# Attention in units of two chunks, unrolled groups, and weights loaded a stage ahead

## The diff under test

Two chunks form a unit (13 units a group, the last of one chunk). ScalarE still makes its exponentials one chunk at a time, but into a tile for the unit; VectorE takes the maximum of the unit in place and makes the product of the unit in one operation each, and TensorE waits once for a unit. The tiles for exponentials and products have two slots of a unit; ScalarE's slot now comes free with the product, not with the maximum. The maxima for the next group lie in the first 9 units, and seven of the first group's share come before its first unit. The groups are unrolled instead of looped. The first group's counts and the second group's masks are loaded by the projection stage. The weights of aggregations and projections are loaded in the stage ahead or earlier, and a projection's products of its weights with the vectors of q and k are made there too (in the second GCN aggregation and in the MLP).

```diff
+class Own:
...
+    def load(self, sp):
+        for tile, src in zip(self.into, self.src):
+            sp.dma_start(tile[:], src).then_inc(self.s_w, 16)
...
+class Projection:
...
+    def load(self, sp):
+        sp.dma_start(self.wt[:, :, 0:D], self.w.rearrange("(h p) n -> p h n", h=2)).then_inc(self.s_w, 16)
+        sp.dma_start(self.wqk[:, 0, :], row_bcast(self.wq, 128, D)).then_inc(self.s_w, 16)
+        sp.dma_start(self.wqk[:, 1, :], row_bcast(self.wk, 128, D)).then_inc(self.s_w, 16)
...
+    def fold(self, dve):
+        wt, wqk, prod, base = self.wt, self.wqk, self.prod, self.base
+        dve.wait_ge(self.s_w, 16 * self.loads)
+        for v in range(2):
+            for h in range(2):
+                dve.tensor_tensor(prod[:, v, h, :], wt[:, h, 0:D], wqk[:, v, :], ALU.mult)
+        dve.drain()
+        for v in range(2):
+            dve.tensor_reduce(wt[:, :, D + v], prod[:, v], AX.X, ALU.add)
+        if self.bias is None:
+            dve.memset(base[:], 0.0)
+        else:
+            dve.drain()
+            for v in range(2):
+                dve.tensor_tensor(prod[0:P, v, 0, :], self.brow[:], wqk[0:P, v, :], ALU.mult)
+            dve.drain()
+            dve.tensor_reduce(base[:], prod[0:P, :, 0, :], AX.X, ALU.add)
+            dve.drain()
+            dve.tensor_tensor(base[:], base[:], self.bqk[:], ALU.add)
+        dve.drain()
...
-                sp.dma_start(wt[:], w.rearrange("(h p) n -> p h n", h=2)).then_inc(s_w, 16)
-                sp.dma_start(brow[:], row_bcast(bias, P, D)).then_inc(s_w, 16)
-                if gin:
-                    sp.dma_start(rb1row[:], row_bcast(rb1, P, D)).then_inc(s_w, 16)
-                    sp.dma_start(eps1[:], row_bcast(eps, P, 1)).then_inc(s_w, 16)
+                for projection in then:
+                    projection.load(sp)
...
+                for projection in then:
+                    projection.fold(dve)
                 with dve.Fori(1, NG) as it:
...
+        self.counts = sb_of(nc, ctx)(f"{name}_counts", [128, GB, N], F16)
+        self.s_cnt = [sem_of(nc, ctx)(f"{name}_cnt{n}") for n in range(NG)]
...
-                sp.dma_start(wt[:, :, 0:D], w.rearrange("(h p) n -> p h n", h=2)).then_inc(s_w, 16)
-                sp.dma_start(wqk[:, 0, :], row_bcast(wq, 128, D)).then_inc(s_w, 16)
-                sp.dma_start(wqk[:, 1, :], row_bcast(wk, 128, D)).then_inc(s_w, 16)
-                if bias is not None:
-                    sp.dma_start(brow[:], row_bcast(bias, P, D)).then_inc(s_w, 16)
-                if bq is not None:
-                    sp.dma_start(bqk[:, 0:1], row_bcast(bq, P, 1)).then_inc(s_w, 16)
-                    sp.dma_start(bqk[:, 1:2], row_bcast(bk, P, 1)).then_inc(s_w, 16)
                 for n in range(NG):
                     sp.dma_start(mx.masks[:, n], piece(k.m_dram, 0, n)).then_inc(mx.s_mask[n], 16)
+                for n in range(NG):
+                    sp.dma_start(mx.counts[:, :, n * GB * P:(n + 1) * GB * P], piece(k.a_dram, 0, n)).then_inc(mx.s_cnt[n], 16)
+                for n in range(NG):
+                    sp.wait_ge(mx.s_max, GB * (n + 1) + 1)
...
-                pe.wait_ge(s_wt, 1)
...
-                dve.memset(k.h[:, :, D:D + 1], 1.0)
+                dve.memset(mx.qmax[:], -BIG)
+                dve.drain().then_inc(mx.s_max, 1)
                 if norm:
                     norm_factors(dve, k, s_var, s_root)
-                dve.wait_ge(s_w, 16 * loads)
-                for v in range(2):
-                    for h in range(2):
-                        dve.tensor_tensor(prod[:, v, h, :], wt[:, h, 0:D], wqk[:, v, :], ALU.mult)
-                dve.drain()
-                for v in range(2):
-                    dve.tensor_reduce(wt[:, :, D + v], prod[:, v], AX.X, ALU.add)
-                dve.drain().then_inc(s_wt, 1)
-                if norm:
                     dve.scalar_tensor_tensor(shift[:], k.mean[:], -1.0, k.rstd[:], ALU.mult, ALU.mult)
...
                 def step(s, i, it=None):
...
-                dve.memset(mx.qmax[:], -BIG)
-                dve.drain().then_inc(mx.s_max, 1)
                 for i in range(GB):
                     step(i, i)
+                dve.memset(k.h[:, :, D:D + 1], 1.0)
...
-    E_SLOTS, P_SLOTS = 2, 3
+    UNITS = (NB + 1) // 2
+    AHEAD, LEAD = 9, 7
...
-        e = sb("e", [P, E_SLOTS + 1, 2, GW], F32)
-        x = sb("x", [P, 2, GB, P], F32)
-        p = sb("p", [P, P_SLOTS + 1, GB, P], F32)
+        e = sb("e", [P, 2, 2, 2 * GW], F32)
+        p = sb("p", [P, 2, GB, 2 * P], F32)
...
-        def e_slot(c):
-            return c % E_SLOTS if c < NB - 1 else E_SLOTS
-        def p_slot(c):
-            return c % P_SLOTS if c < NB - 1 else P_SLOTS
-        def maxima(c):
-            return range(NB * c // AHEAD, NB * (c + 1) // AHEAD) if c < AHEAD else ()
-        def groups(eng, body):
-            body(0, True, False)
-            with eng.Fori(1, NG - 1) as g:
-                body(g, False, False)
-            body(NG - 1, False, True)
+        def unit(u):
+            return range(2 * u, min(2 * u + 2, NB))
+        def at_unit(g, u):
+            return (g * UNITS + u) % 2
+        def counts_of(u):
+            return counts[0:P, :, 2 * u * P:(2 * u + len(unit(u))) * P]
+        def of_unit(tile, u):
+            return tile[:, 0:GB * len(unit(u)) * P].rearrange("p (j n) -> p j n", j=GB)
+        def maxima(g, u):
+            first = LEAD if g == 0 else 0
+            left = NB - first
+            return range(first + left * u // AHEAD, first + left * (u + 1) // AHEAD) if u < AHEAD else ()
+        def groups(body):
+            for g in range(NG):
+                body(g, g == 0, g == NG - 1)
...
-                for n in range(NG):
-                    sp.dma_start(counts[:, n], piece(k.a_dram, 0, n)).then_inc(s_cnt[n], 16)
-                for n in range(NG):
-                    sp.dma_start(masks[:, n], piece(k.m_dram, 1, n)).then_inc(s_mask[n], 16)
                 def body(g, last_mask):
                     for n in range(NG):
                         if not last_mask:
...
+                        sp.wait_ge(s_p, g * UNITS + (GB * (n + 1) + 1) // 2)
+                        sp.dma_start(counts[:, :, n * GB * P:(n + 1) * GB * P], piece(k.a_dram, g + 1, n)).then_inc(s_cnt[n], 16)
...
-                        if not (first and c < E_SLOTS):
-                            act.wait_ge(s_x, g * NB + (c - E_SLOTS + 1))
-                        m = e_slot(c)
-                        act.activation(e[:, m, 0, :], rrow[:, 0].rearrange("p j n -> p (j n)"), ACT.Exp,
-                                       bias=k.q[:, c:c + 1])
-                        act.activation(e[:, m, 1, :], rrow[:, 1].rearrange("p j n -> p (j n)"), ACT.Exp,
+                        u = c // 2
+                        if c % 2 == 0 and g * UNITS + u >= 2:
+                            act.wait_ge(s_p, g * UNITS + (u - 1))
+                        m = at_unit(g, u)
+                        part = slice(c % 2 * P, (c % 2 + 1) * P)
...
                 def body(g, first, last):
-                    for c in range(NB):
-                        dve.wait_ge(s_e, g * NB + (c + 1))
-                        m = e_slot(c)
-                        if c == 0 and not first:
-                            dve.wait_ge(s_p, g * NB)
-                        if c >= 2:
-                            dve.wait_ge(s_p, g * NB + (c - 1))
-                        dve.tensor_tensor(x[:, c % 2].rearrange("p j n -> p (j n)"), e[:, m, 0, :], e[:, m, 1, :],
-                                          ALU.max).then_inc(s_x, 1)
+                    for u in range(UNITS):
+                        many = len(unit(u))
+                        done = g * UNITS + u
+                        dve.wait_ge(s_e, g * NB + (unit(u)[-1] + 1))
+                        m = at_unit(g, u)
+                        x = e[:, m, 0, 0:many * GW]
+                        dve.tensor_tensor(x, x, e[:, m, 1, 0:many * GW], ALU.max).then_inc(s_x, 1)
                         if not last:
-                            for n in maxima(c):
+                            for n in maxima(g, u):
                                 greatest(g + 1, n)
-                        if c % GB == 0:
-                            dve.wait_ge(s_cnt[c // GB], g * 16 + 16)
-                        if not (first and c < P_SLOTS):
-                            dve.wait_ge(s_pv, g * NB + (c - P_SLOTS + 1))
-                        if c == 1 and not first:
+                        for c in unit(u):
+                            if c % GB == 0:
+                                dve.wait_ge(s_cnt[c // GB], g * 16 + 16)
+                        if done >= 2:
+                            dve.wait_ge(s_pv, done - 1)
+                        if u == 1 and not first:
                             take(g - 1)
-                        dve.wait_ge(s_x, g * NB + (c + 1))
-                        dve.scalar_tensor_tensor(p[:, p_slot(c)], x[:, c % 2], 1.0, chunk(counts, c), ALU.min,
```

(158 more changed lines are left out.)

21 lines of the change are left out of this document (2 added, 19 removed).

## The program it belongs to

```python
h = x @ Wv + bv
q = h @ wq + bq
k = h @ wk + bk
e = q[src] + k[dst]
c = jnp.where(e > 0, e, NEG_SLOPE * e)
m = jax.ops.segment_max(c, dst, num_segments=n)
ex = jnp.exp(c - m[dst])
s = jax.ops.segment_sum(ex, dst, num_segments=n)
attn = ex / s[dst]
msg = h[src] * attn[:, None]
out = jax.ops.segment_sum(msg, dst, num_segments=n)
```

## Baseline

| what | measured |
| --- | --- |
| time, median of 3 runs (lowest to highest) | 3477.25 us (3476.47 to 3478.52) |
| profiled execution: its own time / its span | 3476.9 us / 3475.2 us |
| busy over the span: PE, PEld, DVE, ACT | 87%, 69%, 73%, 40% |
| first attention, middle groups, 1725 to 1790 us: PE, DVE, ACT busy of 65 us | 57.84, 61.99, 37.59 |
| first attention, last group, 1860 to 1925 us: PE, DVE, ACT busy of 65 us | 63.75, 48.81, 40.71 |
| second GCN aggregation: PE idle before its first product, ended by the DMA of the bias | 6.0 us |

### Profiler output for the unedited kernel

The page is one execution under the profiler, slowest core; times in us unless marked ns, Lnnn a source line. Parts: engine busy times, 40 slices in busy tenths (PEclk is TensorE's granted clock), DMA queues, the critical chain, the costliest instruction groups (busy, mean ns, idle before and its releaser), DMA issues. The chain is left out here.

```text
span 3475.2 us, 70545 instructions
## 1 busy us (share of the span) xinstructions
PE 3016.4 (87%) x23266; PEld 2387.2 (69%) x23267; DVE 2525.6 (73%) x4932; ACT 1374.4 (40%) x2721; POOL 72.3 (2%) x91
## 2 busy tenths in 40 slices
PE   3999999999959999977889697999995899878885
PEld 3999998888836565645767465676663677656664
DVE  4999999999922222248998444777776899679995
ACT  1333333333310000015556212666664566545553
POOL 0000000000000000000000000100000000000000
PEclk9999999999979999988999898999997899989997
DMA  1112222232333333324331452100001542144311
GB/s 60 35 45 72 72 72 91 91 103 97 106 135 120 108 119 114 120 72 157 121 101 37 135 166 79 19 0 0 0 0 55 184 123 90 48 144 128 112 55 37
DMA packets 188113, 297.63 MB, mean 86 GB/s; under 512 B 27024, under 2 KB 166535, under 8 KB 188040
## 3 DMA queue, kind: packets, MB, share of 16 engines
q1 hardware_dynamic: 179640, 253.53, 23.7%
q0 software_dynamic: 8400, 43.21, 3.3%
HBM read 248.73 MB, written 47.96 MB: 85 GB/s over the span
## 5 line engine op out<-in xcount | busy, mean ns | idle before, releaser
L1267 PE MATMUL ps<-h_att,t_p 125*125 125x257 f32 x3750 | 858.3, 387 | 101.0 <-DVE t_p L1224 82.0
L1267 PEld LDWEIGHTS ps<-h_att,t_p 125*125 125x125 f32 x3750 | 687.6, 189 | 263.9 <-DVE t_p L1224 144.3
L445 PE MATMUL ps<-dst_hot,src_hot 125*128 125x125 f16 x11150 | 653.4, 218 | 1.0
L445 PEld LDWEIGHTS ps<-dst_hot,src_hot 125*128 125x128 f16 x11150 | 633.5, 97 | 15.6 <-DVE src_hot L335 12.5
L335 DVE TENSOR_SCALAR src_hot<-src_iota,src_f 125x3200 f16<-125x3200 f16 x446 | 466.8, 1047 | 0.0
L1121 ACT ACTIVATE t_e<-t_rrow,q 125x625 f32<-125x625 f32 x375 | 306.0, 816 | 345.7 <-DVE t_x L1212 338.6
L385 ACT ACTIVATE r_hi<-ps 125x512 f16<-125x512 f32 x223 | 134.7, 604 | 532.2 <-PE ps L427 532.2
L1224 DVE SCALAR_TENSOR_TENSOR t_p<-t_x,t_counts 125x625 f32<-125x625 f32 x375 | 302.1, 806 | 37.9 <-PE ps L1267 26.2
L1212 DVE TENSOR_TENSOR t_x<-t_e 125x625 f32<-125x625 f32 x375 | 301.2, 803 | 37.3 <-ACT t_e L1123 33.3
L660 PE MATMUL ps<-parts_a,a_ring 125*125 125x512 f16 x1250 | 282.6, 383 | 47.9 <-DMA g_bias<-in_L_gnn_b 47.9
L1123 ACT ACTIVATE t_e<-t_rrow,q_slope 125x625 f32<-125x625 f32 x375 | 300.6, 802 | 0.0
(11 more groups left out here) (237 smaller groups left out, 4042.6 us busy)
## 6 DMA issues: line engine op xcount, KB each, us to landing
a_ring<-a_dram SPq DMA_DIRECT2D x100, 781.2 KB, 4.4
m_masks<-m_dram SPq DMA_DIRECT2D x75, 781.2 KB, 6.2
t_counts<-a_dram SPq DMA_DIRECT2D x75, 781.2 KB, 4.6
ea<-in_eaT SPq DMA_DIRECT2D x224, 125.0 KB, 2.1
a_dram<-a_out POOLq DMA_DIRECT2D x25, 781.2 KB, 4.0
m_dram<-m_out POOLq DMA_DIRECT2D x25, 781.2 KB, 3.7
gi_staged<-in_L_gnn_w SPq DMA_DIRECT2D x10, 512.0 KB, 6.2
xs<-in_x SPq DMA_DIRECT2D x1, 3125.0 KB
```

The lines of the kernel that those rows point to most:

```text
L445: mm = pe.matmul(chunk(c), src_hot[:, i, c, :], dst_hot[:, i, :], start=False, stop=False, skip_group_check=True)
L1267: mm = pe.matmul(k.ps[0:P, j, 0:D + 1], p[:, p_slot(c), j, :], k.h[:, c, :], start=(c == 0), stop=(c == NB - 1))
```

## Timing with the edit

New time over old: 1.0043, so close to no change.

The change made the kernel slower: 3492.97 us (3491.3 to 3494.48, 6 runs) against 3477.88 us before, a ratio of 1.0043 (95% interval 1.003 to 1.0056). The prediction was 3404 us. The profiled execution before has a span of 3475.2 us, the one after of 3489.7 us; "first limits" is VectorE's first reading of the transposed maxima in an attention, "last division" its last reading of the divisor.

What follows compares the result with a forecast made beforehand. VectorE bounds attention groups with maxima left, TensorE the last group; small loads and short VectorE chains bound openings. 25 + 26 + 12 + 10 = 73 us, so 3404 us; range: another 40 us gained to about 3 us lost at each group change.

Steps and rivals of the forecast that it cites:

- Joining chunks, less the coarser hand-over: 1 us a group net: Attention groups: joining's saving, mostly given back by waits at group changes; unrolling included, about 10 us over 9 to 12 groups.
- 22 us of gain: Three attentions: 12 us from the seven maxima ahead and about 10 us from joined chunks, net of the coarser hand-over.
- The prediction's way to slower: Each of 12 group changes costs 9 us more, accumulators freeing a unit later: 108 us outweigh the gains; slower had 0.08.
- Joining chunks saves some 3.7 us a group at most: VectorE in attention groups: about 1,453 ns for a joined 1,250 elements, against 1,609 for two operations of 625.
- Weights a stage ahead: 25 us for the projections, 26 us for the aggregations: Stage openings: three projections lose weight loads and products; four aggregations lose weight waits, 7.6 us in one, about 6 each elsewhere.
- the five mask pieces: Projection opening: awaited before the loop, they may become the last wait, so 25 us was taken for the three projections.
- Seven maxima ahead fill the wait: 6 us a stage, less 2: Attention start: seven 866 ns maxima fill the 7.0 us exponentials wait; the first product waits for two chunks; 12 us in all.

Runs made afterwards that it cites:

- the old unrolled groups: The changed kernel with the attention groups of before (one chunk at a time, no maxima ahead), unrolled instead of looped; early loads and weights kept: 3436.6 us, ratio 0.9875.

## Afterwards

### Why the prediction was wrong

**The main cause.** The unit of two chunks makes every attention longer. With units of one chunk and the rest of the change kept, the kernel took 3431.6 us; with units of two it took 3493.0 us. In the profiled executions the three attentions took 998 us with units of one and 1054 us with units of two. The cost is at the ends of a group, where the slow engine changes, and not in the middle of it.

While VectorE makes the next group's maxima it is the slower one, and TensorE waits for each unit. Without maxima TensorE is the slower one, and the last unit with maxima reaches it with a whole unit still to do: 9 chunks were left at that hand-over against 8, at 2.2 us each. With pairs in the middle of a group only, the group took 70.3 us against 67.7, all of it behind that hand-over, and the kernel 3462.3 us. With pairs throughout, the restart is late too. The limits' rows stand behind whole units in TensorE's order, so that VectorE waits 2.82 us for the next group's first four exponentials, and the division then stands behind 8.4 us of VectorE's work, five maxima among it, where with units of one it was 3.7 us with two maxima. TensorE stood idle 7.15 us for it and not 1.48 us.

This weighs most in the stretch from an attention's first limits to its first division, which took 9.6 us longer with units of two in the first attention, and 29 us in all three, half of the loss. Of the 9.6 us, 3.6 us lie ahead of TensorE's first product, which waits for a whole unit, and 6.0 us behind it.

**Joining chunks, less the coarser hand-over: 1 us a group net.** This step failed. The prediction said that the coarser hand-over makes VectorE wait for four exponentials and TensorE for two units of VectorE's work, and still counted a gain of 1 us a group. The mechanism was named rightly, and the sign of its sum was wrong. The second and third groups became 4 to 6 us longer than before the change, and the three attentions 45 us in all, where 22 us of gain were forecast in them. The sum gave the two waits 2.7 us a group between them (3.7 less 1), from no row, and left out the work that TensorE still has at the last maxima and the maxima that stand ahead of the division. The prediction's way to slower, with a chance of 0.08, put 9 us on each of 12 group changes and came to about 3500 us. That this is near the measured time is luck: 45 us over 12 changes are under 4 us each, and the gains elsewhere were smaller than forecast.

**Joining chunks saves some 3.7 us a group at most.** This bound was set too high. Durations of 805 and 1,454 ns (medians of the product) overlap the next operation. What counts is the step from one start to the next: in these lines of the kernel before, 0.72 us from a maximum (L1212) to what follows it,

```profile
1757.73 0.81 DVE L1212 TENSOR_TENSOR t_x<-t_e 125x625 f32<-125x625 f32 x1
1758.45 0.87 DVE L1150 SCALAR_TENSOR_TENSOR m_qmax<-m_masks,q,m_qmax 125x625 f32<-125x625 bf16 x1
```

and in the changed kernel 1.37 us for the joined one (L1262):

```profile
1746.64 1.45 DVE L1262 TENSOR_TENSOR t_e<-t_e 125x1250 f32<-125x1250 f32 x1
1748.01 2.75 DVE L1201 SCALAR_TENSOR_TENSOR m_qmax<-m_masks,q,m_qmax 125x625 f32<-125x625 bf16 x3
```

That is 2 x 0.72 - 1.37 = 0.07 us for a joined pair. Where no maxima lie between and the product stands right behind its maximum, the step to the product is longer, 0.91 us, and a pair with its product saves more: 2.95 us (1768.33 to 1771.28 us, after) against 3.27 us (1794.66 to 1797.93 us, before). For nine units of the first kind and three of the second this makes some 2.2 us a group, an estimate from these steps; the measured busy time fell by 0.9 us. The Trainium skill, "VectorE: DVE Perf Modes", section on the fixed extra latency per instruction, gives (N + 151) / 0.96 ns for an f32 addition of two tensors, by estimate 808 and 1,459 ns here; the trace agrees for durations. Its table of cycles has 58 + N, by estimate 711 and 1,363 ns, and says that it is too low for the duration of one operation; it is this one that the steps from start to start show.

**Weights a stage ahead: 25 us for the projections, 26 us for the aggregations.** The direction was right, the size too large: all outside the attentions gained 31 us, not 51. TensorE's waits at the openings of the four aggregations became 4.6, 3.6, 3.6 and 7.5 us shorter, 19 us in all. In the second one 2.4 us of 6.0 us remain, and they end with an instruction of TensorE's own queue and not with a load. In the last projection the five mask pieces became the last wait, as feared: VectorE waited 6.23 us for them where it had waited 0.89 us.

```profile
3049.27 0.29 DVE L975 TENSOR_SCALAR p_xin<-y 125x256 f32 x1 [6.23 <-DMA m_masks<-m_dram]
```

And a term was missing: the MLP, from its first to its last bias sum, took 479 us instead of 474. It now holds the loads and products of two projections; which of them costs wasn't tried apart.

**Seven maxima ahead fill the wait: 6 us a stage, less 2.** In a kernel with units of one chunk, taking them back cost 18 us, so 6 us a stage: the first number was right. The 2 us, for a first product that waits for two chunks, were 3.6 us between units of two and of one, and with the later first division the forecast gain of 4 us a stage did not appear: the stretch from the first limits to the first division became 3 to 5 us longer than before the change. Unrolling, put into the net 1 us a group without a size of its own, gained 6 us with the groups of before (3442.8 to 3436.6 us).

**What stays open.** The maximum in place, the two slots and 18 instead of 19 chunks with maxima differ between the old unrolled groups (3436.6 us) and units of one without maxima ahead (3450.0 us). These 13 us weren't taken apart; the traces put all of them into the attentions. Units of two with the division ahead of the next group's maxima weren't tried either, so how much of the loss is the place of the division in VectorE's order, and how much the pair as such, is open.

### What to carry to other kernels

When two engines take turns at being the slow one inside a loop, don't add up each engine's busy time: follow the work that the second engine still has at the moment when the roles change, and then its way to the next restart. Joining steps lengthens that backlog and delays small work that stands behind it in order (here transposes, rows and the division), so make the hand-over coarse only where the receiver is never behind. Price a joined operation by the step from start to start, not by mean durations, and price parts of a bundled change one by one: here the parts without the units of two were worth 49 us.

### What the runs showed of the hardware

After the idle 7.15 us at the group's end of the changed kernel TensorE ran at its lower clock for a while. The granted clock was 0.81 as the mean of the first 9 us, in which the records of its products first came 0.43 us apart (1.2 GHz) and then 0.22 us (2.4 GHz), and 1.00 after that (start:end, us, busy of each engine, clock, DMA).

```profile
1726.96:1736.00 9.04, 9.04 (x34) 7.60 (x35) 8.88 (x13) 2.99 (x5) 0.00 (x0) 0.81 0.31 90
1736.00:1746.62 10.62, 10.49 (x48) 8.42 (x46) 10.45 (x12) 5.83 (x8) 0.00 (x0) 1.00 0.50 151
```

In the kernel before, where the same idle time was 1.6 us, it stayed at 1.00 through the whole group. The Trainium skill, "TensorE: Matmul & The Clock Gate", Part 1, says that the array falls to half its clock after idling; this trace agrees. The slow stretch lies in the part where VectorE is the slower engine, and VectorE waited only 0.2 us on TensorE's products in that group, so little of the loss should be owed to it; no run shows this apart.
